# Attention projections as three products of rounded parts, with one buffer of transposed tokens and the layer norm folded into weights and biases

**Profile.** How to read it: one execution, slowest core, us unless ns; L and a number is a source line. 1 busy time by engine, 2 the same in 40 slices (tenths; PEclk the granted TensorE clock), 3 DMA queues, 4 the chain that set the end, 5 groups by cost and what they waited for, 6 DMA issues and landing times. The chain is left out here.

```text
span 2778.0 us, 58824 instructions
## 1 busy us (share of the span) xinstructions
PE 2609.2 (94%) x22868; PEld 1916.5 (69%) x22868; DVE 1270.0 (46%) x2752; ACT 1223.3 (44%) x3733; POOL 686.1 (25%) x668
## 2 busy tenths in 40 slices
PE   5999999999999999999699999999999969999996
PEld 3665666666666666666489888888988857667663
DVE  3656556565655656556433333333333233333335
ACT  3555545554554555454344344344334414444440
POOL 0334333433433343334121111111211111110110
PEclk8999999999999999999799999999999979999998
DMA  6211222222222221121411111110111035653338
GB/s 162 51 42 39 68 60 59 66 49 60 66 66 62 59 59 39 50 60 40 141 35 43 56 39 37 45 54 34 40 45 51 23 107 152 156 146 90 88 85 298
DMA packets 133859, 202.90 MB, mean 73 GB/s; under 512 B 39140, under 2 KB 118372, under 8 KB 132308
## 3 DMA queue, kind: packets, MB, share of 16 engines
q1 hardware_dynamic: 111624, 169.60, 22.4%
q10 hardware_dynamic: 22032, 30.47, 3.1%
HBM read 98.55 MB, written 63.70 MB: 58 GB/s over the span
## 5 line engine op out<-in xcount | busy, mean ns | idle before, releaser
L466 ACT ACTIVATE prob<-ps,nmax 98x196 f32<-98x196 f32 (+2 forms) x1056 | 433.4, 425 | 486.4 <-DVE nmax L546 486.3
L435 POOL TENSOR_TENSOR prob<-prob,rinv 98x784 f32<-98x784 f32 (+2 forms) x264 | 393.9, 1492 | 814.8 <-DVE rinv L552 814.6
L724 PE MATMUL ps<-xT,wqkv 128*128 128x512 f32 (+2 forms) x1008 | 408.6, 547 | 8.6 <-ACT xT L477 7.2
L546 DVE TENSOR_REDUCE nmax<-ps 98x4 f32<-98x784 f32 (+2 forms) x264 | 255.7, 969 | 184.1 <-PE ps L790 176.2
L724 PEld LDWEIGHTS ps<-xT,wqkv 128*128 128x128 f32 x1008 | 182.8, 192 | 149.8 <-issue 107.4
L1097 ACT ACTIVATE p_hid<-psp,p_fc1b 128x512 f32<-128x512 f32 x192 | 132.1, 688 | 343.0 <-PE psp L1208 229.5
L790 PE MATMUL ps<-kaug,qaug 64*98 64x196 f32 (+2 forms) x2496 | 239.1, 343 | 35.8 <-DVE attnT L583 17.2
L1206 PE MATMUL psp<-p_w_hi,p_hid_hi 128*128 128x384 f32 x768 | 266.5, 347 | 0.0
L790 PEld LDWEIGHTS ps<-kaug,qaug 64*98 64x98 f32 (+2 forms) x2496 | 146.2, 146 | 163.8 <-issue 136.7
L1207 PE MATMUL psp<-p_w_lo,p_hid_hi 128*128 128x384 f32 x768 | 258.9, 337 | 0.0
L1208 PE MATMUL psp<-p_w_hi,p_hid_lo 128*128 128x384 f32 x768 | 258.8, 337 | 0.0
(11 more groups left out here) (144 smaller groups left out, 4328.9 us busy)
## 6 DMA issues: line engine op xcount, KB each, us to landing
ztm<-z SPq DMA_DIRECT2D x68, 192.0 KB, 3.5
y<-yo ACTq DMA_DIRECT2D x17, 768.0 KB, 3.4
xr<-in_x SPq DMA_DIRECT2D x16, 768.0 KB, 4.6
qaug<-qst SPq DMA_DIRECT2D x96, 128.0 KB, 2.3
qaug<-wst SPq DMA_DIRECT2D x96, 128.0 KB, 2.4
x<-xr SPq DMA_DIRECT2D x16, 768.0 KB, 3.6
p_xt<-x SPq DMA_DIRECT2D x64, 192.0 KB, 3.0
x<-p_xt SPq DMA_DIRECT2D x64, 192.0 KB, 2.3
```

What stands on the lines that cost most here:

```text
L435: nc.gpsimd.tensor_tensor(pr, pr, rinv[0:nq, q % 3, :].unsqueeze(2).to_broadcast([nq, GH, KEYS]), ALU.mult).then_inc(prob_ready, 1)
L466: last = nc.scalar.activation(prob[0:nq, q % 3, head, :], ps[0:nq, 2 * (q % 2) + head % 2, (head // 2) * KEYS:(head // 2 + 1) * KEYS], ACT ...
L546: nc.vector.tensor_reduce(nmax[0:nq, q % 3, :].rearrange("p (a b) -> p a b", b=2), src, AX.X, ALU.max, negate=True).then_inc(max_ready, 1)
L724: last = nc.tensor.matmul(ps[:, bank, 0:size], wqkv[:, c, base:base + P], xT[:, parity, c, first:first + size], start=(c == 0), stop=(c == ...
```

**Timings so far.**

| what | value |
|---|---|
| median of three runs | 2778.25 us |
| the profiled execution, its own time | 2779.81 us |
| its span | 2778.0 us |
| TensorE busy over the span (PE) | 2609.2 us, 94% |
| its weight loads (PEld) | 1916.5 us, 69% |
| VectorE (DVE) busy | 1270.0 us, 46% |
| ScalarE (ACT) busy | 1223.3 us, 44% |
| GpSimd (POOL) busy | 686.1 us, 25% |
| products of the projections, L724 | 1008 records, 408.6 us busy, 547 ns each |
| activations that write xT, L477 | 240, 423 to 637 ns, 460 in the middle |

**Computes.**

```python
# B, H, W, D = 8, 32, 32, 384; HEADS, WS = 12, 14; HD = 32
xn = _layer_norm(x, norm1_w, norm1_b)            # (x - mu) * rsqrt(var + EPS) * w + b
xp = jnp.pad(xn, ((0, 0), (0, pad_h), (0, pad_w), (0, 0)))
# windows of 14 x 14 tokens
qkv = win.reshape(Bn, N, D) @ qkv_w + qkv_b
q, k, v = (qkv[0], qkv[1], qkv[2])
attn = jnp.einsum('bqc,bkc->bqk', q * scale, k)  # + relative positions from q
attn = jax.nn.softmax(attn, axis=-1)
out = jnp.einsum('bqk,bkc->bqc', attn, v)
...
x = shortcut + (out @ proj_w + proj_b)
xn2 = _layer_norm(x, norm2_w, norm2_b)
h = jax.nn.gelu(xn2 @ fc1_w + fc1_b, approximate=False)
x = x + (h @ fc2_w + fc2_b)                      # then the spectral layer
```

**Modification.** The projections' weights are multiplied by the layer norm's weight once, ahead of the images, and split into a rounded part and the rest (w_hi, w_lo); the layer norm's bias goes through the weights as 27 products of one column, and the results are added to the biases of q and k and used as one of v. The transposed tokens are split likewise: ScalarE writes xT_hi, VectorE writes the rest, xT_lo. A projection is w_hi xT_hi + w_hi xT_lo + w_lo xT_hi in type fp32r in place of one float32 product. The tokens have one buffer for all images in place of two, so the transposes of the next image stand after the last projections of the current one; v has two buffers of one group in place of one of three, v before its transposes shares q's buffer, and the raw weights lie in the room of attnT. The steps of the side tasks are placed anew.

```diff
@@ -89,7 +89,7 @@
...
-TASKS = ["q0", "q1", "q2", "k0", "h0", "h1", "k1", "t0", "w0", "w1", "t1", "x0", "x1", "x2", "x3"]
+TASKS = ["q0", "q1", "q2", "k0", "h0", "h1", "k1", "t0", "t1", "w0", "w1", "x0", "x1", "x2", "x3"]
...
@@ -157,15 +157,15 @@
...
 place("aggregate", 1, 0, [5])
-place("transpose", 1, 0, [9, 10, 12, 12, 14, 15, 16, 20, 22, 23])
-place("project", 0, 1, [0, 1, 2, 2, 3, 3, 3, 4, 5, 5, 6, 7, 7, 7, 8])
-place("project", 0, 2, [8, 9, 10, 11, 13, 14, 15, 16, 16, 16, 18, 19, 20, 21, 21])
-place("project", 1, 0, [24, 24, 25, 25, 28, 29, 29, 29, 29, 29, 30, 31, 31, 32, 32])
-place("out", -1, 0, [13, 17, 17, 19, 22, 26, 27, 29])
-place("spread", 1, 0, [0, 0, 0, 0, 3, 3, 3, 4, 4, 4])
-place("normalise", 1, 0, [8, 8, 8, 9, 9, 9, 10, 11, 12, 12])
+place("transpose", 1, 0, [17, 17, 19, 21, 21, 22, 22, 23, 23, 24])
+place("project", 0, 1, [0, 0, 1, 2, 2, 3, 4, 5, 5, 6, 6, 6, 7, 7, 8])
+place("project", 0, 2, [8, 9, 9, 11, 12, 12, 14, 15, 16, 18, 18, 20, 20, 20, 20])
+place("project", 1, 0, [25, 25, 26, 26, 26, 27, 28, 28, 28, 28, 29, 30, 30, 32, 32])
+place("out", -1, 0, [10, 13, 18, 19, 24, 29, 29, 31])
+place("spread", 1, 0, [0, 0, 1, 1, 1, 1, 4, 4, 4, 4])
+place("normalise", 1, 0, [8, 8, 8, 9, 9, 9, 9, 9, 9, 10])
 INVERSE_AT = 6
-RESIDUAL = {23: (0, 0), 24: (0, 1), 25: (0, 2), 26: (0, 3), 0: (-1, 4), 1: (-1, 5), 2: (-1, 6), 3: (-1, 7)}
...
@@ -210,7 +210,10 @@
...
-        wqkv = sb("wqkv", [P, CC, 3 * D])
+        def rounded(name, shape):
+            return ctx.enter_context(nc.sbuf_tensor(name, shape, F32R))
+
+        w_hi, w_lo = rounded("w_hi", [P, CC, 3 * D]), rounded("w_lo", [P, CC, 3 * D])
...
@@ -218,17 +221,18 @@
...
-        xT = sb("xT", [P, 2, CC, TOK])
+        xT_hi, xT_lo = rounded("xT_hi", [P, CC, TOK]), rounded("xT_lo", [P, CC, TOK])
...
-        v = sb("v", [KCH, NV, D])
+        v = sb("v", [KCH, 2, NV, P])
...
-        qst, kst, wst, vst = (sb(n, [P, TOK]) for n in ("qst", "kst", "wst", "vst"))
-        kb = sb("kb", [P, NG])
+        qst, kst, wst = (sb(n, [P, TOK]) for n in ("qst", "kst", "wst"))
+        vst = qst
+        kb, qf, vf = (sb(n, [P, NG]) for n in ("kb", "qf", "vf"))
...
@@ -257,6 +262,8 @@
...
+
+        wqkv = attnT.rearrange("p a c t -> p (a c t)")[:, 0:CC * 3 * D].rearrange("p (c n) -> p c n", c=CC)
...
@@ -473,10 +480,8 @@
...
                 act.wait_ge(xhT_done, i * NTL + t + 1)
                 at, n = CHUNKS[TILES[t][0]][1], sum(tokens(m) for m in TILES[t])
-                for c in range(CC):
-                    last = nc.scalar.activation(xT[:, parity, c, at:at + n], ps[:, bank, c * n:(c + 1) * n], ACT.Identity,
-                                                bias=lnp[:, 1, c:c + 1], scale=lnp[:, 0, c:c + 1])
-                last.then_inc(xnT_ready, 1)
+                nc.scalar.activation(xT_hi[:, :, at:at + n], ps[:, bank, 0:CC * n].rearrange("p (c n) -> p c n", c=CC),
+                                     ACT.Identity).then_inc(xT_hi_ready, 1)
...
                 if kind == "t":
-                    nc.scalar.activation(vst[:, h * HALF:(h + 1) * HALF], ps[:, bank, :], ACT.Identity).then_inc(vt_ready, 1)
+                    if h == 0:
+                        act.wait_ge(q_placed, (group + 1) * N_PLACED)
+                    nc.scalar.activation(vst[:, h * HALF:(h + 1) * HALF], ps[:, bank, :], ACT.Identity,
+                                         bias=vf[:, g:g + 1]).then_inc(vt_ready, 1)
                     return
...
             act.wait_ge(small_loaded, N_SMALL)
+            act.wait_ge(weights_loaded, 16)
+            for c in range(CC):
+                nc.scalar.activation(w_hi[:, c, :], wqkv[:, c, :], ACT.Identity, scale=lnp[:, 0, c:c + 1]).then_inc(w_hi_ready, 1)
             for t in range(NTL):
-                normalised(0, 0, t, t % 8)
-
-            nc.scalar.activation(kb[:, :], qkb[:, NG:2 * NG], ACT.Identity, scale=SCALE).then_inc(kb_ready, 1)
-            act.wait_ge(kb_ready, 1)
+                normalised(0, 0, t, t % 7)
+
+            act.wait_ge(bias_ready, 3)
             for n in range(NTASK):
                 evacuate(0, 0, n, FIRST_BANK[n])
...
@@ -629,6 +639,12 @@
...
+            def low_part(i, t, bank):
+                at, n = CHUNKS[TILES[t][0]][1], sum(tokens(m) for m in TILES[t])
+                dve.wait_ge(xT_hi_ready, i * NTL + t + 1)
+                nc.vector.tensor_tensor(xT_lo[:, :, at:at + n], ps[:, bank, 0:CC * n].rearrange("p (c n) -> p c n", c=CC),
+                                        xT_hi[:, :, at:at + n].bitcast(F32), ALU.subtract).then_inc(xT_lo_ready, 1)
...
@@ -641,6 +657,19 @@
             dve.wait_ge(small_loaded, N_SMALL)
             for t in range(NTL):
                 normalise(0, t)
+            for c in range(CC):
+                dve.wait_ge(w_hi_ready, c + 1)
+                nc.vector.scalar_tensor_tensor(w_lo[:, c, :], wqkv[:, c, :], lnp[:, 0, c:c + 1], w_hi[:, c, :].bitcast(F32),
+                                               ALU.mult, ALU.subtract).then_inc(w_lo_ready, 1)
+            dve.wait_ge(through_weights, 1)
+            sums = ps[:, 7, 0:3 * NG]
+            nc.vector.tensor_tensor(qf[:, :], sums[:, 0:NG], qkb[:, 0:NG], ALU.add).then_inc(bias_ready, 1)
+            nc.vector.tensor_tensor(kb[:, :], sums[:, NG:2 * NG], qkb[:, NG:2 * NG], ALU.add).then_inc(bias_raw, 1)
+            nc.vector.tensor_copy(vf[:, :], sums[:, 2 * NG:3 * NG]).then_inc(bias_ready, 1)
+            dve.wait_ge(bias_raw, 1)
+            nc.vector.tensor_scalar(kb[:, :], kb[:, :], SCALE, None, ALU.mult).then_inc(bias_ready, 1)
+            for t in range(NTL):
+                low_part(0, t, t % 7)
             dve.wait_ge(zeroed, N_ZERO)
             pad(0)
             for n in range(NTASK):
@@ -672,6 +701,8 @@
...
                         normalise(image, k)
+                    elif kind == "transpose":
+                        low_part(image, k, task_bank(q, n))
...
@@ -693,7 +724,7 @@
...
-                    pe.wait_ge(xnT_ready, (i + 1) * NTL)
+                    pe.wait_ge(xT_lo_ready, (i + 1) * NTL)
...
                 else:
                     base = {"q": 0, "k": D, "t": 2 * D}[kind] + g * P
                     first, size = PIECES[h] if kind == "q" else (h * HALF, HALF)
-                    for c in range(CC):
-                        last = nc.tensor.matmul(ps[:, bank, 0:size], wqkv[:, c, base:base + P],
-                                                xT[:, parity, c, first:first + size], start=(c == 0), stop=(c == CC - 1))
+                    for n, (weights, moving) in enumerate(((w_hi, xT_hi), (w_hi, xT_lo), (w_lo, xT_hi))):
+                        for c in range(CC):
+                            last = nc.tensor.matmul(ps[:, bank, 0:size], weights[:, c, base:base + P],
+                                                    moving[:, c, first:first + size], start=(n == 0 and c == 0),
+                                                    stop=(n == 2 and c == CC - 1))
                 last.then_inc(proj_done, 1)
...
                 elif kind == "transpose":
-                    pe.wait_ge(xnT_ready, i * NTL + k + 1)
+                    pe.wait_ge(xT_lo_ready, i * NTL + k + 1)
...
             pe.wait_ge(small_loaded, N_SMALL)
+            pe.wait_ge(weights_loaded, 16)
+            for m in range(3 * NG):
+                for c in range(CC):
+                    last = nc.tensor.matmul(ps[:, 7, m:m + 1], wqkv[:, c, m * P:(m + 1) * P], lnp[:, 1, c:c + 1],
+                                            start=(c == 0), stop=(c == CC - 1))
+            last.then_inc(through_weights, 1)
             for t in range(NTL):
-                if t >= 8:
-                    pe.wait_ge(xnT_ready, t - 7)
-                transpose(0, t, t % 8)
-            pe.wait_ge(weights_loaded, 16)
+                if t >= 7:
+                    pe.wait_ge(xT_lo_ready, t - 6)
+                transpose(0, t, t % 7)
+            pe.wait_ge(w_lo_ready, CC)
```

More of the change, by code:

```diff
@@ L159 @@
 place("aggregate", 1, 0, [5])
-place("transpose", 1, 0, [9, 10, 12, 12, 14, 15, 16, 20, 22, 23])
-place("project", 0, 1, [0, 1, 2, 2, 3, 3, 3, 4, 5, 5, 6, 7, 7, 7, 8])
-place("project", 0, 2, [8, 9, 10, 11, 13, 14, 15, 16, 16, 16, 18, 19, 20, 21, 21])
-place("project", 1, 0, [24, 24, 25, 25, 28, 29, 29, 29, 29, 29, 30, 31, 31, 32, 32])
-place("out", -1, 0, [13, 17, 17, 19, 22, 26, 27, 29])
-place("spread", 1, 0, [0, 0, 0, 0, 3, 3, 3, 4, 4, 4])
-place("normalise", 1, 0, [8, 8, 8, 9, 9, 9, 10, 11, 12, 12])
+place("transpose", 1, 0, [17, 17, 19, 21, 21, 22, 22, 23, 23, 24])
[5 more added lines that the diff above has]
+place("normalise", 1, 0, [8, 8, 8, 9, 9, 9, 9, 9, 9, 10])
 INVERSE_AT = 6
-RESIDUAL = {23: (0, 0), 24: (0, 1), 25: (0, 2), 26: (0, 3), 0: (-1, 4), 1: (-1, 5), 2: (-1, 6), 3: (-1, 7)}
+RESIDUAL = {23: (0, 0), 24: (0, 1), 25: (0, 2), 26: (0, 3), 2: (-1, 4), 3: (-1, 5), 4: (-1, 6), 5: (-1, 7)}
 LEAD = NU
@@ L247, in attention_block @@
```

(30 more changed lines are left out.)

**Outcome.** Run time went down by 1.2%.

The changed kernel takes 2744.9 us (median of four runs, 2742.5 to 2748.43), against 2778.28 us before: a ratio of 0.9879, 95% interval 0.9866 to 0.9891. That is 33.4 us faster, inside the forecast range and 8 us above the forecast time. The profiled execution took 2742.77 us with a span of 2741.0, 37.0 us less than the profiled execution before.

What follows compares the result with a forecast made beforehand. TensorE was taken to bound the attention stage, busy 1215.7 of 1256.8 us. From 2778 us, 58 saved by the products, 7 given back at the start and 10 in the stage made 2737 us, range 2718 to 2760.

Steps and rivals of the forecast that it cites:

- The saving: Projection products in the attention stage: 2.5 us less per group, 58 us off the path for 23 groups.
- The tasks of 512 columns: Four projection tasks per group (k and t): 2.77 us to the next start becomes 2.29, 0.48 us less each.
- The two of 392 columns: Two q projection tasks per group: some 0.3 us saved by each, estimated by columns.
- The one of 240 columns: One q projection task per group: saves about nothing, being short against its weight loads.
- the longer way of the tokens: Attention stage: tiles pass ScalarE then VectorE, with crowded transposes; 1 to 2 us per image, 10 us in all given back.
- the 0.99 of before: TensorE's granted clock before the change, between the first scores and the end of attention.
- The start: Before the first scores: 8 us later, less 1.5 us saved in the first projections, entered as 7 us given back.
- The products of one column: At the start, 27 one-column products in 54 records on TensorE: some 9 us and more at the low clock.
- ScalarE's part: At the start, ScalarE's 9.9 us for the tokens shrinks to about half.
- the first projections: At the start, TensorE's first projections with rounded products: 1.5 us saved.
- The forecast's way to a slower kernel: Single token buffer and crowded transposes stall TensorE at seven image changes, start costs 20 us: 2785 us; slower had chance 0.05.

**Why the prediction was right.**

**The main cause, confirmed: the rounded products are cheaper on an engine that bounds the stage.** TensorE was busy 1217 of 1258 us in attention, and a projection task of 512 columns went from 2.77 to 2.31 us between starts. With only the products put back to one in float32 and all else as changed, the kernel took 2812.4 us, some 64 us more than with three rounded ones, at a like mean granted clock (0.970 or 0.971 in three of its four executions, 0.969 or 0.970 in the changed kernel). The Trainium skill (FP8 and Floating Point Precision, TensorE Precision Notes) says that true float32 takes four passes through the array. The trace is in keeping with it: a float32 product of 512 columns takes 0.86 us, in two records 0.43 us apart, and a rounded one 0.233 us, so that three rounded ones take 0.70.

**The saving was put at 58 us and is 64.** The tasks of 512 columns were right, 0.48 us forecast and 0.46 measured. The two of 392 columns were undersized: two in a row took 4.15 us before and take 3.40 after, 0.38 us saved by each where 0.3 was guessed. The one of 240 columns, put at about nothing, saves some 0.2 us. That makes 2.8 us a group for the seven tasks, 64 us in 23 groups.

**In the stage the forecast had a term for the longer way of the tokens and none for the clock, and the clock cost more.** The forecast gave back 10 us for tiles that now pass ScalarE and then VectorE, and for seven of ten transposes crowded into three steps (the placing has six in three steps, seven in four). The term was of the right kind: with VectorE's part of the split left out for images 1 to 7, the work from one image change to the next (the steps in which the next image's tokens are transposed) took 151.0 us instead of 152.9, both with the clock up, so this part alone costs 1.9 us an image. Other parts of the change win most of it back. An image took 160.9 us before and takes 152.9 with the clock up, 8.0 less, where its three groups of products save 8.4: all else together costs 0.4 us an image, about 3 us in seven.

What the forecast missed is the clock. At an image change TensorE is idle 0.3, 0.2 and 1.6 us within 5 us, and at four of the seven this is followed by 10 to 14 us at a granted clock of 0.50, 1.2 GHz in place of 2.4. Over the stage, (1 - granted clock) times the time went from 6.8 to 39.2 us. An image with such a fall took 157.8 us and one without 152.9, so that a fall costs up to 4.9 us. With token transposes repeated inside the idle time, which leaves the chain of waits as long as it was, the clock stayed up at all seven and the kernel took 2728.1 us, some 18 us less although it did more. Nothing in the forecast allowed for a clock that the change could bring down; it took the 0.99 of before as given. The Trainium skill (TensorE: Matmul & The Clock Gate, HAM oscillation) describes a kernel whose TensorE falls back to half speed in the waits between its bursts of products, so that each burst starts slow; there the waits are for DMA and longer. Here the clock fell behind gaps of which the longest was 1.58 us.

**Most of this idle time comes from a wait on VectorE, which works in the order of the program.** Its part of the split waits for ScalarE's rounded part, which stands behind four exponentials, and the maxima and copies of the units stand behind it: 49 us of waits in 42 cases. With that part left out for images 1 to 7, the longest idle time at an image change was 0.95 us instead of 1.58, the clock stayed up at the image changes, and the kernel took 2715.3 us.

**The start was put at 7 us and cost 0.3 us.** The products of one column took 11.65 us where 9 were estimated, and the first projection began 5.7 us later. But ScalarE's part shrank from 9.9 to 4.8 us and the split on VectorE ran beside it. TensorE then worked the first projections at a granted clock of 1.00, where it had worked them partly at half speed (0.90 between 33.7 and 63.3 us), and a group of them is 2.8 us shorter at full clock, where the forecast took 1.5. When the first scores came the delay had been made up.

**The sum.** Forecast: 58 saved, 17 given back, 41 us faster. Measured: 33 us faster by the medians, 37 us between the two profiled executions. The latter is made up of 64 saved by the products, some 18 given back to the clock at the image changes, about 3 to the rest of an image and 0.3 at the start. The remaining 6 us or so were not taken apart; they lie in the first and the last image, where the clock falls too (near 157, 217 and 1256 us). The total came out close by luck in part: 6 us too little for the products, 7 too much for the start and some 7 too much for the way of the tokens offset most of the clock's 18, which were left out. The forecast's way to a slower kernel, a stall of 6 us or more at each image change and 20 us at the start, did not come.

**What stays open.** The seven image changes show the same three gaps (0.34, 0.22, 1.58 us), and the clock falls at four of them in this execution. No run shows what picks the four. The sum of (1 - granted clock) times the time is an upper bound for the cost: with the transposes repeated, the stage's sum fell by 24.9 us and its length by 17.2, since not every us at half speed was on a path that TensorE set.

**What to carry to other kernels.**

When TensorE bounds a stage, split rounded products are worth their extra instructions. But whatever feeds them through a second engine should not make that engine wait in the middle of its other work. After a reordering read the granted clock in windows of a few us, not only waits and idle time: here 5 us more idle time came with 32 us more of clock deficit, (1 - granted clock) times the time, and some 18 us of time. A cheap test is to do harmless work twice inside the gap, and to see that a stretch at full clock is as long as it was; if the kernel still gets faster, the clock was the cost.

**What the runs showed of the hardware.**

Repeating work made the kernel faster. Eight repeats of three transposes per image, placed in gaps of 0.3, 1.6 and 1.1 us, kept the granted clock at 1.00 at seven image changes and took 18 us off. With VectorE's part of the split left out, the longest gap at an image change was 0.95 us instead of 1.58, and the clock stayed at 1.00 as well.

The 54 records of the one-column products took 11.65 us, 0.22 us apart, although they stream one column each; every one of them has a weight load of 128x128 beside it. A float32 product of one column with new weights, two records or 0.43 us, costs more here than a rounded one of 512 columns (0.233 us).
